# Attention weights transposed, and the mask written, by 64x64 quarters of the matmul array

**Profile.** One profiled execution on the slowest core, in us unless ns is written; L12 is line 12 of the kernel. 1 busy time (PEld: TensorE's weight loads), 2 busy tenths in 40 slices (PEclk: granted clock), 3 DMA queues, 4 the chain that ended last, 5 costly groups with the idle time before them and its releaser, 6 DMA issues. The chain is left out here.

```text
span 647.6 us, 11534 instructions
## 1 busy us (share of the span) xinstructions
PE 574.6 (89%) x4405; PEld 423.4 (65%) x4405; DVE 362.2 (56%) x989; ACT 226.8 (35%) x537; POOL 175.9 (27%) x229
## 2 busy tenths in 40 slices
PE   2298979999999999999999999999999899896580
PEld 2274557776767788757667787767677678685230
DVE  1126377676457754794486565854776646434230
ACT  2101455423156532231474423322754221540130
POOL 5003455412246203123263131133452300100112
PEclk9577989999999999999999999999999999998686
DMA  9480120000000010030100100101910029403100
GB/s 242 102 274 1 37 74 3 2 1 1 21 19 2 2 37 1 9 105 1 39 1 3 37 1 2 39 1 39 348 44 1 3 62 365 169 2 126 61 3 6
DMA packets 23225, 36.94 MB, mean 57 GB/s; under 512 B 2598, under 2 KB 18696, under 8 KB 23167
## 3 DMA queue, kind: packets, MB, share of 16 engines
q1 hardware_dynamic: 20418, 34.19, 16.9%
q10 hardware_dynamic: 1774, 1.49, 0.7%
q0 software_dynamic: 976, 0.47, 0.5%
HBM read 30.99 MB, written 5.59 MB: 56 GB/s over the span
## 5 line engine op out<-in xcount | busy, mean ns | idle before, releaser
L838 PE MATMUL ps<-a2T,glu_area 128*128 128x296 f32 x352 | 89.3, 414 | 2.8 <-ACT a2T L1017 2.8
L838 PEld LDWEIGHTS ps<-a2T,glu_area 128*128 128x128 f32 x352 | 66.3, 190 | 23.0 <-issue 3.0
L861 PE MATMUL ps<-a2T,gate_area 128*128 128x296 f32 x256 | 72.3, 422 | 1.9 <-ACT a2T L1014 1.9
L871 PE MATMUL ps<-gate_area,hid 128*128 128x256 f32 (+1 forms) x320 | 73.1, 383 | 0.0
L1214 POOL TENSOR_TENSOR mix<-mix,share 128x592 f32<-128x592 f32 x32 | 40.1, 1254 | 106.9 <-DVE share L1420 106.9
L871 PEld LDWEIGHTS ps<-gate_area,hid 128*128 128x128 f32 (+1 forms) x320 | 57.1, 182 | 11.5
L1190 POOL TENSOR_SCALAR var_eps<-mv 128x3 f32<-128x3 f32 (+1 forms) x32 | 7.6, 238 | 207.0 <-DVE mv L1338 207.0
L733 PE MATMUL ps<-front,hid 128*128 128x256 f32 (+1 forms) x240 | 56.0, 390 | 0.8 <-issue 0.7
L861 PEld LDWEIGHTS ps<-a2T,gate_area 128*128 128x128 f32 x256 | 45.6, 190 | 16.7 <-issue 5.4
L850 PE MATMUL ps<-glu_area,hid 128*128 128x256 f32 (+1 forms) x240 | 54.4, 379 | 0.0
L733 PEld LDWEIGHTS ps<-front,hid 128*128 128x128 f32 (+1 forms) x240 | 44.1, 187 | 11.1 <-issue 2.5
(11 more groups left out here) (183 smaller groups left out, 932.2 us busy)
## 6 DMA issues: line engine op xcount, KB each, us to landing
front<-in_x SPq DMA_DIRECT2D x11, 576.0 KB, 5.6
front<-in_L_ffn_exp_wi SPq DMA_DIRECT2D x3, 1024.0 KB, 11.0
front<-in_L_ffn_exp_wo SPq DMA_DIRECT2D x3, 1024.0 KB, 12.6
mix<-in_L_ffn_exp_wi SPq DMA_DIRECT2D x3, 1024.0 KB, 10.0
mix<-in_L_ffn_exp_wo SPq DMA_DIRECT2D x3, 1024.0 KB, 12.4
glu_area<-in_L_attn_w SPq DMA_DIRECT2D x3, 640.0 KB, 7.2
token_rows<-y SPq DMA_DIRECT2D x3, 528.0 KB, 3.1
gate_area<-in_L_ffn_gate_wi SPq DMA_DIRECT2D x1, 1024.0 KB, 9.6
```

Of the source, the lines that this page charges most:

```text
L838: mm = pe.matmul(bank(kind, g, i)[:, 0:HALF], w[:, k, :], a2T[:, k, n * HALF:(n + 1) * HALF], start=(k == 0), stop=(k == DM - 1))
L861: mm = pe.matmul(bank("gate", g, i)[:, 0:HALF], gwi_s[:, k, f * P:(f + 1) * P], yT[:, k, n * HALF:(n + 1) * HALF], start=(k == 0), stop=(k ...
L871: mm = pe.matmul(bank("logit", g, t)[0:n, 0:D], hidT[:, f, a:a + n], gwo_s[:, f, :], start=(f == 0), stop=(f == FT - 1))
```

**Starting point.**

| | before |
|---|---|
| time, median of 3 runs | 649.39 us (649.0 to 649.86) |
| profiled execution, its own time | 649.55 us |
| its span | 647.6 us |
| TensorE (PE) busy | 574.6 us, 89% |
| TensorE weight loads (PEld) busy | 423.4 us, 65% |
| VectorE (DVE) busy | 362.2 us, 56% |
| ScalarE (ACT) busy | 226.8 us, 35% |
| GpSimd (POOL) busy | 175.9 us, 27% |
| mean granted TensorE clock | 0.945 of full |

**Computes.**

```python
scores = jnp.einsum('bqhd,bkhd->bhqk', q, k) * scale
scores = jnp.where(mask[None, None], scores, jnp.finfo(scores.dtype).min)
probs = jax.nn.softmax(scores, axis=-1)
out = jnp.einsum('bhqk,bkhd->bqhd', probs, v).reshape(b, s, -1)
```

**Modification.** The two jobs of a pair become one, with 32 matmuls of 37x37 against an identity in the place of 8 transposes of 128x128. Each works in one 64x64 quarter of the array: rows 64m read block m of heads and write to bank m, columns 64j are image j. The 8 head pairs then lie side by side, 296 columns a bank, so the copy on ScalarE has 296 columns for 512, and the product with V reads 74 columns in a row. Both banks have to be vacant first and are announced at the end. The mask of a bank is written by two quarter matmuls in the place of one over the whole array.

```diff
--- before.py
+++ after.py
@@ -381,7 +381,7 @@
         kx = kx_area.rearrange("p (b m h n) -> p b m h n", b=2, m=DM, h=4)
         probs = mix.cut(3 * 16 * PITCH).rearrange("p (b h n) -> p b h n", b=3, h=16)
         probsT_area = mix.cut(2 * 2 * 4 * P)
-        probsT = probsT_area.rearrange("p (b r n) -> p b r n", b=2, r=2)
+        probsT = probsT_area[:, 0:2 * 2 * 8 * SEQ].rearrange("p (b m n) -> p b m n", b=2, m=2)
         even = mix.cut(2 * DM * 2 * SEQ).rearrange("p (b m n) -> p b m n", b=2, m=DM)
         u_even, h_even = mix.cut(NT * D), mix.cut(NT * D)
         u_odd, h_odd = sb("u_odd", [P, NT * D]), sb("h_odd", [P, NT * D])
@@ -776,8 +776,10 @@
                     all_read(pe, "qkT", g, range(NT))
                 pe.wait_ge(kx_ready, g * PAIRS + i + 1)
                 sides = [ps[:, b + r, 0:8 * SEQ] for r in range(2)]
-                for r in range(2):
-                    pe.matmul(sides[r], ident_bf[:], mask_bf[:], start=True, stop=False, skip_group_check=True)
+                for m in range(DM):
+                    for r in range(2):
+                        own = slice(64 * r, 64 * r + 64)
+                        pe.matmul(sides[r][PITCH * m:PITCH * (m + 1), :], ident_bf[own, own], mask_bf[own, :], start=True, stop=False, skip_group_check=True)
                 for j in range(2):
                     a = (2 * i + j) * SEQ
                     for m in range(DM):
@@ -787,14 +789,19 @@
                                            start=False, stop=True, skip_group_check=True)
                 filled(mm, "score", g, i)
 
-            def turn_shares(g, i):
-                p, r = i // 2, i % 2
-                vacant_for(pe, "turn", g, i)
+            def turn_shares(g, p):
+
+                for m in range(2):
+                    vacant_for(pe, "turn", g, 2 * p + m)
                 pe.wait_ge(probs_ready, g * PAIRS + p + 1)
-                for j in range(4):
-                    src = probs[:, p % 3, (4 * r + j) * 2:(4 * r + j) * 2 + 2, :].rearrange("p a n -> p (a n)")
-                    mm = pe.transpose(bank("turn", g, i)[:, j * P:(j + 1) * P], src, ident)
-                filled(mm, "turn", g, i)
+                for h in range(8):
+                    for j in range(2):
+                        for m in range(2):
+                            own = slice(PITCH * m, PITCH * m + SEQ)
+                            mm = pe.matmul(bank("turn", g, 2 * p + m)[PITCH * j:PITCH * (j + 1), h * SEQ:(h + 1) * SEQ], probs[own, p % 3, 2 * h + j, :], ident[own, own],
+                                           start=True, stop=True, skip_group_check=True)
+                            if (h, j) == (7, 1):
+                                filled(mm, "turn", g, 2 * p + m)
 
             def attend(g, i):
                 pair, j = i // 2, i % 2
@@ -807,11 +814,10 @@
                 b = bank("out", g, i)[:, 0:2 * 2 * SEQ].rearrange("p (m e c) -> p m e c", m=DM, e=2)
                 for m in range(DM):
                     for q in range(4):
-                        r, s = q // 2, q % 2
-                        pT = probsT[64 * j:64 * j + SEQ, pair % 2, r, :].rearrange("p (h n) -> p h n", h=4)
+                        pT = probsT[64 * j:64 * j + SEQ, pair % 2, m, 2 * q * SEQ:2 * (q + 1) * SEQ].rearrange("p (e n) -> p e n", e=2)
                         mm = pe.matmul(b[32 * q:32 * q + 32, m, :, :],
                                        V[64 * j:64 * j + SEQ, pair, m * P + 32 * q:m * P + 32 * q + 32],
-                                       pT[:, 2 * s:2 * s + 2, PITCH * m:PITCH * m + SEQ], start=True, stop=True, skip_group_check=True)
+                                       pT, start=True, stop=True, skip_group_check=True)
                 filled(mm, "out", g, i)
 
             def merge(g, t):
@@ -916,8 +922,8 @@
                     value(g, i)
                 elif kind == "score":
                     score(g, i)
-                elif kind == "turn":
-                    turn_shares(g, i)
+                elif kind == "turn" and i % 2 == 0:
+                    turn_shares(g, i // 2)
                 elif kind == "out":
                     attend(g, i)
                 elif kind == "wo":
@@ -1045,9 +1051,9 @@
                 act.activation(probs[:, s % 3, :, 0:SEQ], probs[:, s % 3, :, 0:SEQ], ACT.Exp).then_inc(exp_ready, 1)
 
             def turn_shares(g, p):
-                for r in range(2):
-                    full_of(act, "turn", g, 2 * p + r)
-                    emptied(act.activation(probsT[:, p % 2, r, :], bank("turn", g, 2 * p + r), ACT.Copy), "turn", g, 2 * p + r)
+                for m in range(2):
+                    full_of(act, "turn", g, 2 * p + m)
+                    emptied(act.activation(probsT[:, p % 2, m, :], bank("turn", g, 2 * p + m)[:, 0:8 * SEQ], ACT.Copy), "turn", g, 2 * p + m)
 
             def even_heads(g, i):
                 full_of(act, "out", g, 2 * i + 1)
```

**Estimate beforehand.** TensorE was taken to set the pace: 0.27 us (turning) plus 0.12 (mask) make 0.39 a pair, 10 us over 26 counted pairs, cut to 8.5 for steps light in gate work; forecast 641 us, range 634 to 648.

**Effect.** Run time went up by 1.2%.

The changed kernel took 658.11 us (median of 4 runs, 654.52 to 661.49), the kernel before 649.62 us beside it (649.0 to 650.73). The ratio is 1.0122, with a 95% interval of 1.0074 to 1.017. The profiled execution took 654.52 us, the quickest of the four, with a span of 652.6 us.

A forecast was written before the change was run, and what follows sets the result against it.

The forecast's parts named there:

- the turning of the weights by quarters: Transposition on TensorE: 64 small records in 0.75 us where a pair took 1.02, so 0.27 us saved a pair.
- half the moving columns, half the time: Transposition, scaled from the V product: 64 records take 0.88 us at its pace, 0.44 if half the columns halve it.
- one drain of 0.15 us: Transposition on TensorE: a drain put at 0.15 us, added to the 0.44 us for 64 records.
- The mask: Mask matmuls on TensorE: four quarters run together, saving a third of the mask's 0.34 us, 0.12 a pair.
- Group 0: Mix of group 0: the mask already waits 0.24 us for VectorE, so a quarter of its 8 pairs count.
- The way to slower: Small quarters at 20 ns a record: transposition 1.28 us, 0.26 more than now; time 654 us; slower by over 0.2%: 0.09.
- ScalarE and the late announcement: ScalarE's copies shrink from 599 ns by perhaps a third, worth nothing; announcing both banks late costs nothing.

**Why the prediction was wrong.**

The prediction was 641 us, some 8.5 us faster; measured were 8.5 us slower. **The main cause is the turning of the weights by quarters: it was to save 0.27 us a pair, and it costs about 12 us in all.** The kernel with only the mask by quarters ran at 0.9944 of the time before, the one with both at 1.0127. The loss has two parts of about one size. One is in the mixes of groups 1 to 3, where gate work of the group before keeps TensorE busy: 4.3 us more in the traces than with the mask alone (3.6 in the one with group 0 whole). The other is in the stage of group 0, from its first mask matmul to its gated unit: 3.1 and 5.3 us more in the two traces of the changed kernel. With group 0 turned whole and all else as changed, the ratio fell to 1.0011; with group 0 alone turned by quarters, it was 1.0013. Both are 0.7% above the mask alone, and 0.5 of the 1.8% remain unexplained, within the intervals.

**The step that failed: half the moving columns, half the time.** The prediction took the product with V, 32 records of 74 moving columns in 0.44 us, and scaled it to 64 records of 37: between 0.44 and 0.88 us, 0.75 with a drain. It priced the stream and forgot the load. In the product with V the stationary operand has 32 columns; in the turning it has 64, since the padding of each block goes in with the 37 keys. The job held TensorE for 1.01 us behind scores, where the transposes had taken 1.02 (or 0.93 ahead of a gate block), and for 1.07 us between gate blocks, where they had taken 0.87. With 37 stationary columns and nothing else changed it held it for 0.73 us, and the bursts of four records came 36 ns apart in the place of 58. That shows what set the job's length. That 0.73 is near the 0.75 forecast is luck: the forecast had no term for the load. The Trainium skill states, in "TensorE: Matmul & The Clock Gate", section "LDWEIGHTS (loading the stationary operand)", that a load takes as many ns as it has columns divided by 1.2. By that an estimate is 53 ns for 64 columns and 31 for 37; the measured bursts are about 5 ns above both.

With 37 columns the mixes of groups 1 to 3 were 2.2 us shorter than with whole-array turning and the same mask. So the turning by quarters can gain there, but 0.09 us a pair and not 0.27; the whole kernel still took 651.2 us, because of group 0.

**Handovers were priced once, at the wrong place.** The sum had one drain of 0.15 us, which no row showed, in the lower bound of the turning alone. In all traces it costs 0.09 us to go from whole-array work to small tiles, and the first whole-array gate matmul behind small tiles holds TensorE 0.35 us where the next ones hold it 0.25. The transposes were whole-array work and paid neither between gate blocks. The quartered turning pays both: the gate block ahead of it takes 1.20 us for 1.10, the one behind it 1.19 for 1.09. Transposition and gate block behind it together went from 1.96 to 2.26 us. Between scores and the product with V, which are small tiles as well, it adds neither. The Trainium skill says in "TensorEngine Tiling (Array Packing)", section "Key Properties", that changing the tiling mode drains the engine; the 0.09 us agree with that, though no run isolated a drain.

**The mask was sized right, in part by luck.** 0.12 us a pair, 3.8 us in all, were forecast. Alone it gave 3.6 us (0.9944 of 649.6). The mask and scores took 0.26 us less, and the block ahead of the mask 0.09 more, since the handover that lay between mask and scores now lies there: 0.17 us in all. Part of that turned into longer waits for VectorE.

**Group 0 was thought harmless, and wasn't.** The prediction counted its pairs at a quarter, because the mask waits for VectorE there. What it didn't consider is TensorE's clock. In every trace the granted clock falls to 1.2 GHz, half of full, 83 to 86 us into the span, during a pause of 2.6 to 2.9 us in which TensorE waits for VectorE or up to 1.6 us behind it. That is before the first turning, so the turning doesn't make it fall. What differs is when it rises: at 88.6 to 91.5 us in the three traces with whole-array turning in group 0, at 93.9 to 102.1 in the five with quartered turning, and in four of these five it falls again before the stage ends. The three hold 3.4 to 6.8 us at half clock and last 48.3 to 49.4 us; the five hold 10.2 to 20.5 us and last 51.4 to 57.8. Two kernels that differ in the turning of group 0 alone had a mean granted clock of 0.951 to 0.961 (by quarters, 11 of 12 executions) and 0.962 to 0.967 (whole, 7 of 10).

The same 12 embedding matmuls took 2.84 us at full clock and 5.23 at half, so a microsecond at half clock loses about 0.46 us. By that estimate 1.6 of the 3.1 us lost in group 0 in the first trace of the changed kernel are clock, and 4.7 of the 5.3 in the second. The clock isn't all of it: the turning alone by quarters took 656.8 us even in the execution with a mean clock of 0.967. Why the clock stays down, whether by the small tiles or by the pauses, was not tried and stays open; in the trace with 37 columns it fell again 0.5 and 0.6 us after the pauses of 0.88 and 1.64 us told below.

**Instruction supply.** 3680 more instructions (15214 for 11534) brought pauses within TensorE's jobs that no semaphore explains: 0.48 and 0.69 us in group 0 of the first trace (the two turning jobs took 1.79 and 2.00 us for 1.01) and 0.36 in group 3, up to 0.88 and 1.64 in the kernel with 37 columns, none of that kind in the three kernels that turn group 0 whole. The instruction queue's packets rose from 38 to 53. The traces tie the two together: there are 12 such pauses of 0.2 us or more in the five traces with quartered turning in group 0, and every one ends 1.2 to 1.6 us after a packet of 16 KB of that queue has landed, though the packets land 3.3 us apart or more. So the pauses are most likely waits for instructions; no kernel was run that changes the supply alone.

**The way to slower** in the prediction was a higher price for each record, 20 ns, and 654 us. Records came at 14.6 ns (58 over 4), so that wasn't it; the time was lost by the load of columns, the handovers, the pauses and the clock.

**ScalarE and the late announcement** were right: the copies fell from 599 to 416 ns and the time didn't follow, and the product with V waited for a copy once, 0.5 us, where it had waited once, 0.4 us.

The span ahead of the first mix differs between single traces by 2 us (it starts 78.0 to 80.0 us into the span), and that from the last group's gated unit to the end by 3.6 us (129.8 to 133.4). Both differ as much between kernels that are the same there, and I don't put them down to the change.

**What to carry to other kernels.**

Price a small tile by the longer of its two sides, the moving and the stationary columns. Here, in 32-bit data, a burst of four took 36 ns with 37 moving and 37 stationary columns, 58 with 37 and 64, 128 with 148 and 64. And look in the rows' form for padding that is loaded with it: here 27 useless columns of 64 cost 0.34 us a pair. Count how often the engine goes between whole-array work and small tiles; a job that is quartered alone among whole-array jobs pays on both sides (0.1 us each here), one that stands next to quartered jobs doesn't. Where TensorE already pauses, a change that shortens or scatters its work may cost clock, and eight times as many records may outrun the supply of instructions: read the granted clock and the pauses of that stage before counting a gain, and weigh it apart from the dense stages.

**What the runs showed of the hardware that I had not expected.**

Four 64x64 quarters of 32-bit data stream side by side at the pace of one: a burst of four of the scores (148 moving columns) came every 128 ns, where one whole-array record of the gate with 296 columns took 250 ns, and four bf16 mask quarters of 296 columns started within 10 ns of one another and gave way to the scores after 150 ns. The turning itself by quarters can't use the one-record transpose: each of its matmuls has two records, as the count of 2048 for 1024 matmuls shows. The Trainium skill's page "TensorEngine Tiling (Array Packing)", section "Restrictions", lists the transpose mode for 32-bit data among what column tiling disables.

Records of 37x37 came 9 ns apart on average (36 over 4), stationary load and all. Smallness as such was no limit down to that pace inside a job, apart from the pauses told above.
